# Gate spreads of the first mixture of experts: one 128-row product per expert step, or two 64-row products issued together

**Profiler page.** One profiled execution on the slowest core, in us unless ns is written; L12 is line 12 of the kernel. 1 busy time (PEld: TensorE's weight loads), 2 busy tenths in 40 slices (PEclk: granted clock), 3 DMA queues, 4 the chain that ended last, 5 costly groups with the idle time before them and its releaser, 6 DMA issues. The chain is left out here.

```text
span 502.6 us, 7291 instructions
## 1 busy us (share of the span) xinstructions
PE 419.5 (83%) x2282; PEld 311.4 (62%) x2282; DVE 335.4 (67%) x924; ACT 272.7 (54%) x635; POOL 261.1 (52%) x299
## 2 busy tenths in 40 slices
PE   3668998899899979967898667697888899788797
PEld 3556886678688635556677334254564698456696
DVE  4787464767985287988766657766745501799943
ACT  1675756566576558634666635255551486244441
POOL 1445988877688569538777557634310000244510
PEclk9897999899999989999999856789995999799889
DMA  8600000000000170000000000300300000000001
GB/s 357 252 1 0 2 1 2 0 0 2 0 2 0 40 297 0 2 1 0 1 1 1 1 1 1 115 0 2 132 37 1 1 1 1 1 0 1 1 1 42
DMA packets 2198, 16.36 MB, mean 33 GB/s; under 512 B 368, under 2 KB 1008, under 8 KB 1264
## 3 DMA queue, kind: packets, MB, share of 16 engines
q1 hardware_dynamic: 2160, 15.90, 8.2%
HBM read 15.38 MB, written 0.52 MB: 32 GB/s over the span
## 5 line engine op out<-in xcount | busy, mean ns | idle before, releaser
L422 POOL TENSOR_TENSOR ln_rstd<-ln_var_eps,half_neg 128x2 f32<-128x2 f32 x32 | 22.6, 705 | 114.2 <-DVE ln_var_eps L1664 114.1
L1889 DVE TENSOR_TENSOR scores<-region,banks 128x512 f32<-128x512 f32 x64 | 43.7, 684 | 41.0 <-ACT region L1487 18.3
L1487 ACT ACTIVATE region<-banks 128x512 f32<-128x512 f32 x68 | 40.6, 599 | 35.4 <-PE banks L811 32.3
L1402 ACT ACTIVATE scores<-scores 128x512 f32<-128x512 f32 x48 | 30.3, 631 | 53.8 <-DVE scores L1958 31.6
L518 POOL TENSOR_TENSOR rounded_scores<-scores,rounded_probsT 128x512 fp32r<-128x512 f32 x32 | 42.6, 1331 | 9.6 <-ACT rounded_probsT L1494 9.5
L907 PEld LDWEIGHTS banks<-in_first,scores 128*128 128x128 f32 x192 | 24.8, 149 | 32.0 <-issue 15.2
L1692 DVE SCALAR_TENSOR_TENSOR in_first<-banks,tanh_gain,in_first 128x256 f32<-128x256 f32 x28 | 13.3, 475 | 38.0 <-PE banks L1149 29.4
L907 PE MATMUL banks<-in_first,scores 128*128 128x128 f32 x192 | 31.3, 288 | 7.4 <-ACT scores L1402 4.2
L446 POOL TENSOR_TENSOR scores<-scores 128x192 f32<-128x192 f32 x48 | 28.7, 598 | 10.3 <-ACT scores L1542 5.6
L1494 ACT CAST rounded_probsT<-scores 128x512 fp32r<-128x512 f32 x48 | 29.5, 615 | 8.2 <-DVE scores L1889 8.1
L2073 DVE SCALAR_TENSOR_TENSOR scores<-banks,gates,scores 128x192 f32<-128x192 f32 x64 | 26.6, 417 | 9.5 <-PE banks L985 7.9
(11 more groups left out here) (309 smaller groups left out, 1255.6 us busy)
## 6 DMA issues: line engine op xcount, KB each, us to landing
in_moe0a<-p_moe0a SPq DMA_DIRECT2D x1, 2176.0 KB, 12.0
in_moe0b<-p_moe0b SPq DMA_DIRECT2D x1, 2176.0 KB, 16.7
w_high<-p_mixw SPq DMA_DIRECT2D x1, 2048.0 KB, 7.6
in_moe0b<-p_moe2b SPq DMA_DIRECT2D x1, 2048.0 KB, 8.6
in_moe0a<-p_moe2a SPq DMA_DIRECT2D x1, 2048.0 KB, 7.7
w_high<-p_gqa SPq DMA_DIRECT2D x1, 1408.0 KB, 6.0
in_first<-p_first SPq DMA_DIRECT2D x1, 1228.0 KB, 5.3
in_attn<-p_attn SPq DMA_DIRECT2D x1, 993.0 KB, 7.3
```

The source lines that it names most:

```text
L1402: A(S[:, i % 6, :], S[:, i % 6, :], ACT.Exp, scale=1.0 if s == 4 else SCALE[s])\
L1487: A(H1[:, i % 2, :], PS[:, 6 + i % 2, :], ACT.Gelu_apprx_tanh).then_inc(sig["h1"], 1)
L1889: tt(Hg[:, i % 2, :], H1[:, i % 2, :], PS[:, 4 + i % 2, :], ALU.mult).then_inc(sig["hg"], 1)
```

**Old kernel.**

- median of 3 executions: 504.55 us (503.94 to 507.64)
- profiled execution, its own time: 504.43 us
- profiled execution, span: 502.6 us
- PE (TensorE matmul) busy: 419.5 us, 83%
- DVE (VectorE) busy: 335.4 us, 67%
- ACT (ScalarE) busy: 272.7 us, 54%
- POOL (GpSimd) busy: 261.1 us, 52%
- L872, the gate spreads: 64 matmuls of 128x512, issued between 43.1 and 168.2 us

**Computes.**

```python
def _L0_ffn_ref(hidden_states, router_weight, expert_bias, w1, w2, sw1, sw2):
    E, K, H, F = (64, 6, 128, 64)
    ...
    CAP = 2 * ((T * K + E - 1) // E)                      # 48
    scores = jax.nn.sigmoid(x @ router_weight.T)
    _, top_idx = jax.lax.top_k(scores + expert_bias[None, :], K)
    top_scores = jnp.take_along_axis(scores, top_idx, axis=1)
    probs = top_scores / (jnp.sum(top_scores, axis=-1, keepdims=True) + 1e-20)
    ...
    valid = pos < CAP
    ...
    hmid = jax.nn.gelu(jnp.einsum('ech,ehf->ecf', xs, w1), approximate=True)
    y = jnp.einsum('ecf,efh->ech', hmid, w2).reshape(E * CAP, h)
    pair_w = jnp.where(valid, probs.reshape(-1)[order], 0.0)
    y_pair = y[jnp.minimum(slot, E * CAP - 1)] * pair_w[:, None]
    out = jnp.zeros((t, h), x.dtype).at[token_of].add(y_pair)
    shared = jax.nn.gelu(x @ sw1.T, approximate=True) @ sw2.T
    return (out + shared).reshape(b, s, h)
```

**Change tried.** The constant matrix now holds, in each of four groups of 32 rows, a pattern for 32 experts: rows 0 to 63 of `gT` carry the high and low gates of one half of the experts, rows 64 to 127 those of the other half. The order of the experts' weights is changed so that an even gated step uses experts of the first half and the odd step after it experts of the second half. At each even gated step TensorE issues both spreads, each with 64 rows and 512 columns, one on rows 0 to 63 and one on rows 64 to 127, into the two gate banks. They come after the step's second-matrix products, where before the spread came ahead of them, and wait for the multiplication of the step just before (`hg` of i - 1) instead of the one two steps back. The low parts of the gates are computed by two instructions on 32 rows each instead of one on 64. The weights in DRAM are laid out by the host in the new order.

```diff
--- before.py
+++ after.py
@@ -809,6 +809,23 @@
                     mm(o, wts_[0][:, m, :], hi, start=first, stop=False)
                     mm(o, wts_[0][:, m, :], lo, start=False, stop=False)
                     return mm(o, wts_[1][:, m, :], hi, start=False, stop=last)
+
+                def gates_pair(i):
+
+                    hf, m = divmod(i, STEPS1)
+                    g = m - SHARED1
+                    if g < 0 or g % 2:
+                        return
+                    if i == SHARED1:
+                        pe.wait_ge(sig["spread_set"], len(CUT1) - 1)
+                    if g == 0:
+                        pe.wait_ge(sig["gT_set"], hf + 1)
+                    if gated1(i) > 2:
+                        pe.wait_ge(sig["hg"], gated1(i - 1))
+                    for r in range(2):
+                        rows = slice(E0 * r, E0 * (r + 1))
+                        mm(bank(4 + (i + r) % 2), spread64[rows, (g + r) * P:(g + r + 1) * P],
+                           gT[rows, hf * HALF:(hf + 1) * HALF], start=True, stop=True).then_inc(sig["mG"], 1)
 
                 for i in range(2 * STEPS1 + LAG1):
                     if i < 2 * STEPS1:
@@ -861,16 +878,6 @@
                         three(bank(6 + i % 2), w1, m, hThi[:, t], hTlo[:, t], True, True).then_inc(sig["mA"], 1)
                         if i == SHARED1:
                             values24(2)
-                            pe.wait_ge(sig["spread_set"], len(CUT1) - 1)
-                        if m == SHARED1:
-                            pe.wait_ge(sig["gT_set"], hf + 1)
-                        if not shared1(i):
-
-                            if gated1(i) > 2:
-                                pe.wait_ge(sig["hg"], gated1(i - 2))
-                            g = m - SHARED1
-                            mm(bank(4 + i % 2), spread64[:, g * P:(g + 1) * P], gT[:, t], start=True, stop=True)\
-                                .then_inc(sig["mG"], 1)
                     if i >= LAG1:
                         v = i - LAG1
                         hf, m = divmod(v, STEPS1)
@@ -879,6 +886,8 @@
                         pe.wait_ge(sig["h_lo"], v + 1)
                         three(bank(2 + hf), w2, m, E_hi[v % 4], E_lo[v % 4], m == 0, m == STEPS1 - 1)\
                             .then_inc(sig["hg_used"], 1)
+                    if i < 2 * STEPS1:
+                        gates_pair(i)
                     if i == HALF1 + LAG1 + FIN:
                         finish(0)
 
@@ -1851,10 +1860,12 @@
 
                     if hf:
                         dve.wait_ge(sig["ggT_mm"], hf)
-                    g = GG[:].rearrange("p j (k e) -> p j k e", k=2)
-                    pos = PS[:, hf, 256:512].rearrange("p (j e) -> p j e", j=4)
+                    n = E0 // 2
+                    g = GG[:].rearrange("p j n -> p (j n)").rearrange("p (m k e) -> p m k e", k=2, e=n)
+                    pos = PS[:, hf, 256:512].rearrange("p (m e) -> p m e", e=n)
+                    weight = wts[:].rearrange("p j e -> p (j e)").rearrange("p (m e) -> p m e", e=n)
                     for k in range(2):
-                        m = stt(g[:, :, k, :], pos, float(CAP0), wts[:], ALU.is_lt, ALU.mult)
+                        m = stt(g[:, :, k, :], pos, float(CAP0), weight, ALU.is_lt, ALU.mult)
                     m.then_inc(sig["gg_set"], 1)
 
             def gates_out(hf):
@@ -1862,8 +1873,9 @@
 
                 g = gT[:, hf * HALF:(hf + 1) * HALF]
                 link(cp(g, PS[:, GT1[hf], :]))
-                tt(g[64:128, :], PS[64:128, GT1[hf], :], g[64:128, :].bitcast(F32), ALU.subtract)\
-                    .then_inc(sig["gT_set"], 1)
+                for r in (slice(32, 64), slice(96, 128)):
+                    m = tt(g[r, :], PS[r, GT1[hf], :], g[r, :].bitcast(F32), ALU.subtract)
+                m.then_inc(sig["gT_set"], 1)
 
             def setup_mix():
                 dve.wait_ge(load["mix"], 16)
@@ -2244,6 +2256,9 @@
         return a
 
     p = np.arange(P)
+
+    places = [2 * (g % 2 * E0 // 4 + g // 2) + j for g in range(E0 // 2) for j in range(2)]
+    places = np.array(places)
     ctx = f["ctx_1024"].reshape(B * KEYS, C).T
     ctx2 = np.repeat(ctx.reshape(C, B, 1, KEYS), 2, axis=2).reshape(C, -1)
     cols = np.arange(T)
@@ -2257,12 +2272,12 @@
         "ident": np.eye(P, dtype=np.float32), "headmask": (p[:, None] // D == np.arange(H)).astype(np.float32),
         "gain": np.concatenate([rows(f["g_xattn"]), rows(f["g_ffn"])], axis=1),
         "router0": f["L0_ffn_router_weight"].T, "ebias0": rows(f["L0_ffn_expert_bias"]),
-        "earlier": (p[:, None] < p).astype(np.float32), "half64": (p[:, None] % E0 == np.arange(E0)).astype(np.float32),
+        "earlier": (p[:, None] < p).astype(np.float32), "half64": (p[:, None] % (E0 // 2) == places % (E0 // 2)).astype(np.float32),
         "wq2": f["L1_xattn_w_q"].T, "wk2": f["L1_xattn_w_k"].T, "wv2": f["L1_xattn_w_v"].T, "wo2": f["L1_xattn_w_o"].T,
         "wq4": f["L2_xattn_Wq"], "wk4": f["L2_xattn_Wk"], "wv4": f["L2_xattn_Wv"], "wo4": f["L2_xattn_Wo"],
         "parity": (p[:, None] // KEYS == np.arange(2)).astype(np.float32),
-        "w1_0": np.concatenate([f["L0_ffn_sw1"].T, f["L0_ffn_w1"].transpose(1, 0, 2).reshape(C, -1)], axis=1),
-        "w2_0": np.concatenate([tiles(f["L0_ffn_sw2"].T), tiles(f["L0_ffn_w2"].reshape(-1, C))], axis=1),
+        "w1_0": np.concatenate([f["L0_ffn_sw1"].T, f["L0_ffn_w1"][places].transpose(1, 0, 2).reshape(C, -1)], axis=1),
+        "w2_0": np.concatenate([tiles(f["L0_ffn_sw2"].T), tiles(f["L0_ffn_w2"][places].reshape(-1, C))], axis=1),
         "sim": f["L1_ffn_sim_matrix"], "gates": rows(f["L1_ffn_gates"]),
         "qkv3": qkv3.transpose(1, 0, 2).reshape(C, -1),
         "o3": tiles(f["L1_ffn_o_proj"].reshape(-1, C)),
```

**After the run.** The kernel now needs 0.8% more time.

| | median | range | ratio to before |
|---|---|---|---|
| before | 504.86 us (6 runs) | 503.94 to 507.64 | |
| after | 509.44 us (6 runs) | 508.42 to 511.49 | 1.008 [1.0054, 1.0106] |

The kernel became slower by 4.6 us; the forecast was 500.3 us, with a range of 497.3 to 505.3 us.

What follows compares the result with a forecast made beforehand. TensorE was taken to set the pace in the experts' stage. From 504.55 us, 7.4 saved by pairing, 2.7 lost to place and wait and 0.5 to the extra subtraction gave 500.3 us, range 497.3 to 505.3 us.

Steps and rivals of the forecast that it cites:

- TensorE sets the pace in a gated step: Experts' stage: seven 512-column products follow without a gap, one every 0.23 us, so a step costs about 1.6 us.
- two 64-row products on different rows run side by side: Gate spreads: two such products overlap, a pair taking 0.21 us at full clock, as much as one 128-row product.
- The step that failed: Gated steps of both halves: each pair saves one slot, 2 x 16 pairs x 0.23 us = 7.4 us on TensorE.
- the pair's later place and tighter wait: Experts' stage: even-step gates come some 0.7 us later and wait for the multiplication just before; 2 to 3 us lost.
- the longer subtraction of the low gates: Low gates: an extra 32-row subtraction once per half, perhaps 0.5 us in the first, where the gates are waited for.
- The counter-case: VectorE stalls TensorE 0.5 us in each of 32 pairs: about 513 us, in half 505; slower by over 1% given 0.06.

**Why the prediction was wrong.**

**What the forecast had right.** It said that TensorE sets the pace in a gated step, with a product of 512 columns every 0.23 us and no gap between them, and that two 64-row products on different rows run side by side. The first holds for the last steps of the stage, where two steps of seven products each take 3.26 us before, but not throughout (TensorE is busy for 23.93 of the 28 us from 68 to 96 us). The second holds for pairs in a row. In the later stage of before, at a granted clock of 1.00, such pairs follow each other every 0.22 to 0.23 us (timeline, PE and PEld, of before; L1042 and L1043 are the two products of a pair):

```profile
276.49 0.39 PE L1042 MATMUL banks<-rounded_w_high,rounded_probsT 64*128 64x512 f32 x1
276.53 0.39 PE L1043 MATMUL banks<-rounded_w_high,rounded_probsT 64*128 64x512 f32 x1
276.71 0.39 PE L1042 MATMUL banks<-rounded_w_high,rounded_probsT 64*128 64x512 f32 x1
276.75 0.39 PE L1043 MATMUL banks<-rounded_w_high,rounded_probsT 64*128 64x512 f32 x1
277.07 0.14 PEld L992 LDWEIGHTS banks<-in_first,scores 128*128 128x128 f32 x1 [0.36 <-issue]
277.08 0.33 PE L992 MATMUL banks<-in_first,scores 128*128 128x128 f32 x1
```

With every pair issued twice in the changed kernel, the second pair cost 0.24 us for two products.

**The step that failed.** From the distance of one pair of 64-row products to the next the forecast concluded that a pair costs one slot also between 128-row products, and booked 32 x 0.23 = 7.4 us as saved. A row of a run of pairs says nothing of the change from one kind of product to the other. There the trace of after shows 0.32 us into the pair, 0.43 us through it and 0.34 us for the first product behind it, 1.09 us in all, or 0.62 us net of the two slots of 0.233 us that those neighbours take anyway. Two 128-row spreads cost 0.47 us. Each pair thus adds 0.16 us (two steps take 3.42 us, from the pair at 158.55 us to the next at 161.97 us, where before they take 3.26 us), where 0.23 us less was forecast. **This is the main cause of the loss**: 32 x 0.16 = 5 us as an upper bound, for TensorE doesn't set the pace in every step, against 4.6 us between the medians. The last row above but one gave the warning already before the change: the weight load of the 128-row product behind the last pair starts late, 0.36 us after the one before it had ended.

**Shown by the runs.** With two 128-row products instead of the 64-row pair, issued together at the same place and behind the same wait (the rows of the gates and the order of the experts as before), the kernel took 504.87 us (ratio 0.9992, interval 0.9972 to 1.0012), and two steps 3.26 us: the loss was gone. The new rows and order alone, with one 128-row product per step at the old place, made the kernel no slower (504.60 us, ratio 0.996; such a product adds up the gates of two steps' experts, so only its time counts). With single 64-row products at the old place the kernel took 519.12 us (1.0258) and two steps 4.04 us, since it changes over twice in every step. The sum holds in both: 12 x 0.233 + 2 x 0.62 = 4.04 us, and 12 x 0.233 + 0.62 = 3.42 us.

**Among pairs, and between 128-row products.** Around a pair between 128-row products the weight loads sat idle for 0.36 and 0.24 us, while a second pair right behind the first cost 0.24 us in all, about one product's slot. The Trainium skill, "TensorEngine Tiling (Array Packing)", section Key Properties, has that changing the tiling mode drains TensorE, while tiles of one mode load and compute independently. By that rule a pair between 128-row products pays twice and a pair behind a pair doesn't; the trace agrees, with these numbers. The Trainium skill, "TensorE: Matmul & The Clock Gate", section Measured speedup vs the span model, counts a pack as one matmul and about 4 ns for each further tile. The trace agrees for pairs in a row only (0.22 to 0.23 us for two products); between 128-row products the measured 0.62 us decides.

**The other terms.** The forecast put 2 to 3 us on the pair's later place and tighter wait. The waits came (VectorE waited 21.4 us for spreads, 3.2 us before), but with the place and the waits alone the kernel was not measurably slower (in its trace the stage took 142.3 us, 141.3 us before), so this term was too large. The forecast put 0.5 us on the longer subtraction of the low gates; it cost 0.7 us on VectorE ahead of the first spread (1.39 us for two instructions instead of 0.69 us for one), but the layout alone, with it, made the kernel no slower (504.60 us, 0.996). The counter-case, VectorE stalling TensorE by 0.5 us in most pairs and so 505 to 513 us, had the measured time inside it, but by a mechanism that the kernel with two 128-row products at the same place and wait excludes. That the measured time lies in its range is luck.

**Where the loss lies, and what is open.** In the traces of the kernels before and after, the experts' stage, from its first to its last product, takes 141.3 us before and 145.8 us after: 1.6 us more up to the last second-matrix product of the first half (which starts at 115.96 us before and 118.30 us after), and 2.9 us more behind it, where 16 pairs at 0.16 us would give 2.6 us. One trace of each kernel doesn't say how far the later place, about 1 us in the trace with two 128-row products, shares in this. In the first half other engines' work also paces the steps. With every pair issued twice the kernel lost only 2.3 us more by the medians, where 7.4 us would be due if every step were TensorE's. The range of that kernel is wide (511.63 to 517.03 us), so this number is rough; in its trace, which is of the slowest execution, the stage takes 150.3 us, 4.5 us more than with single pairs.

**What to carry to other kernels.**

Two 64-row products side by side cost one slot only among their own kind. Between 128-row products such a group pays about 0.39 us on top (0.62 us less one slot of 0.233 us), so with products of 512 columns one pair does not earn it back: by the sum, n pairs in a row take 0.39 + 0.23 n us against 0.47 n us, and the gain begins at about two pairs. With every pair issued twice, four 64-row products between 128-row ones cost 3.65 - 12 x 0.233 = 0.85 us, where four 128-row ones would cost 0.93 us; that such a group makes a kernel faster was not run. In a trace of before, look at the first product and the first weight load behind such a group, not at the distance within it; PEld idle "<-issue" next to a change of shape (`64*128` beside `128*128`) is the sign, and so is an idle time of the same 0.36 us put down to an engine that had already finished.

**What the runs showed of the hardware.**

- A weight load of a 128-row product behind a 64-row one, or the other way round, does not start while the product ahead streams: PEld sat idle for 0.36 us ahead of the 64-row load and 0.24 us behind it, at a granted clock of 1.00, although the load itself takes 0.19 us either way.
- A single 64-row product between 128-row ones costs as much as a pair: 0.33, 0.43 and 0.33 us around it, against 0.32, 0.43 and 0.34 us.
